# Last stage of a fused eight-core kernel: the second pair's steps placed a round apart, its picks and third layer ahead of the expert rounds, the output in thirds

**Profile.** One profiled execution on the slowest core, in us unless ns is written; L12 is line 12 of the kernel. 1 busy time (PEld: TensorE's weight loads), 2 busy tenths in 40 slices (PEclk: granted clock), 3 DMA queues, 4 the chain that ended last, 5 costly groups with the idle time before them and its releaser, 6 DMA issues. The chain is left out here.

```text
span 384.9 us, 7429 instructions; the slowest of 8 cores (379.7 to 384.9 us)
## 1 busy us (share of the span) xinstructions
PE 344.1 (89%) x2544; PEld 200.9 (52%) x2544; DVE 288.2 (75%) x661; ACT 235.1 (61%) x629; POOL 181.3 (47%) x198
## 2 busy tenths in 40 slices
PE   7888999897999999899998998899978689899994
PEld 3252333325666677667676676586545333443442
DVE  1667868896899899989898879999866553576332
ACT  1552321553799999779997996784614653446450
POOL 2097492180375447989698944987331100110000
PEclk9999959998899999989999999899999999999997
DMA  7994310380027301830166000000000007000700
GB/s 161 347 350 140 130 29 0 101 245 26 1 63 219 89 3 62 232 77 2 34 180 161 1 2 3 1 3 2 0 3 0 0 4 163 2 0 7 183 0 22
DMA packets 12874, 29.31 MB, mean 76 GB/s; under 512 B 3460, under 2 KB 9636, under 8 KB 12324
## 3 DMA queue, kind: packets, MB, share of 16 engines
q1 hardware_dynamic: 12836, 28.83, 26.4%
HBM read 23.66 MB, written 5.16 MB: 75 GB/s over the span
## 5 line engine op out<-in xcount | busy, mean ns | idle before, releaser
L1283 ACT ACTIVATE a_e<-a_s,a_nmx 128x384 f32<-128x384 f32 x192 | 110.6, 596 | 16.9 <-DVE a_nmx L1390 15.9
L1390 DVE TENSOR_REDUCE a_nmx<-a_s 128x1 f32<-128x384 f32 x192 | 96.5, 550 | 13.6 <-PE a_s L1090 13.3
L1100 PE MATMUL a_t<-w,a_e 128*128 128x128 f32 x576 | 80.0, 276 | 0.7 <-POOL a_e L1014 0.6
L1100 PEld LDWEIGHTS a_t<-w,a_e 128*128 128x128 f32 x576 | 68.3, 142 | 7.2 <-issue 1.3
L1014 POOL TENSOR_SCALAR a_e<-a_e,a_ratio 128x384 f32<-128x384 f32 x96 | 54.7, 589 | 36.5 <-DVE a_ratio L1400 36.1
L1283 ACT ACTIVATION_READ_ACCUMULATOR a_e<-a_s,a_nmx 128x1 f32 x192 | 42.0, 219 | 0.0
L2043 ACT ACTIVATE k_gl<-k_l 128x768 f32<-128x768 f32 x36 | 27.5, 808 | 23.3 <-PE k_l L1967 23.2
L1090 PE MATMUL a_s<-a_ke,a_qe 96*128 96x384 bf16 x96 | 26.7, 333 | 6.5 <-ACT a_e L1283 6.1
L1090 PE MATMUL a_s<-n_ke,n_qe 96*128 96x384 bf16 x96 | 26.9, 340 | 4.7 <-ACT a_e L1283 2.5
L1967 PE MATMUL k_l<-k_hTr,w 64*128 64x384 f32 x144 | 28.8, 513 | 2.6 <-ACT k_gl L2043 1.5
L1289 ACT COPY a_dt<-a_t 128x384 f32<-128x384 f32 x48 | 23.5, 490 | 9.8 <-PE a_t L1100 9.5
(11 more groups left out here) (403 smaller groups left out, 653.2 us busy)
## 6 DMA issues: line engine op xcount, KB each, us to landing
w<-pack_dram SPq DMA_DIRECT2D x1, 3478.0 KB, 27.9
n_scratch<-n_parts SPq DMA_DIRECT2D x12, 288.0 KB, 2.6
k_wb<-k_gates SPq DMA_DIRECT2D x8, 384.0 KB, 6.4
n_qe<-n_scratch SPq DMA_DIRECT2D x12, 192.0 KB, 3.4
n_ke<-n_scratch SPq DMA_DIRECT2D x12, 192.0 KB, 4.0
a_qe<-n_scratch SPq DMA_DIRECT2D x12, 192.0 KB, 3.7
a_ke<-n_scratch SPq DMA_DIRECT2D x12, 192.0 KB, 4.1
x_r<-x_dram SPq DMA_DIRECT2D x4, 512.0 KB, 10.2
```

Of the source, the lines that this page charges most:

```text
L1100: mm = pe.matmul(t_ps[at % 2][:, 128 * j:128 * j + 128], E[at % RING][:, m, 128 * j:128 * j + 128], W("ident"), start=(m == 0), stop=(m == ...
L1283: act.activation(E[at % RING][:, m, :], s_ps[u % 2][:, m, 0:L], ACT.Exp, bias=nmx[:, u % 4, m:m + 1], accum_out=z[n % 2][:, u, m:m + 1]).t ...
L1390: v.tensor_reduce(nmx[:, u % 4, m:m + 1], s_ps[u % 2][:, m, 0:L], AX_X, ALU.max, negate=True).then_inc(s["mx"], 1)
```

**Starting point.**

| what | value |
|---|---|
| time, median of 3 (lowest to highest) | 387.22 us (384.64 to 388.77) |
| profiled execution: its own time / span of its slowest core | 386.71 us / 384.9 us |
| spans of the 8 cores | 379.7 to 384.9 us |
| the last stage on the slowest core | 282.1 us to the end |
| TensorE / VectorE / ScalarE busy in 270 to 385 us | 98.59 / 62.74 / 50.35 us of 115 |
| granted clock of TensorE, 270 to 370 us / 370 to 385 us | 1.00 / 0.83 |
| last matmul ends, last addition starts, store is issued | 380.6 / 380.63 / 381.22 us |

**Computes.**

```python
h = h + _L0_ffn_ref(_layernorm(h), ...)   # shared MLP + 4 experts, top 2 picked and weighted
h = h + _L1_attn_ref(_layernorm(h), ...)  # gated operator, group norm, gate, output projection
h = h + _L1_ffn_ref(_layernorm(h), ...)   # shared MLP + 8 experts
return h

def _L0_ffn_ref(x, ...):
    all_out, shared = _experts_mlp(x, ...), _shared_mlp(x, ...)     # three layers each
    gates = softmax(x @ gW + gb)
    topv, topi = top_k(gates, 2)
    topw = softmax(topv)
    return shared + sum(take_along_axis(all_out, topi) * topw)

def _L1_attn_ref(x, ...):
    ...
    y = _group_norm(y, gn_weight, gn_bias)    # 64 groups of 64 channels: one channel each
    return (y * silu(x @ wg)) @ wo + bias

def _L1_ffn_ref(x, ...):
    shared = gelu(x @ W1s + b1s) @ W2s + b2s
    topw, topi = top_k(softmax(x @ Wr), 2)
    mask = one_hot(topi, 8) weighted by topw / sum(topw)
    h = gelu(einsum('bsd,edf->bsef', x, W1p) + b1p)     # 8 experts, 64 -> 256
    priv = einsum('bsef,efd->bsed', h, W2p) + b2p
    return shared + sum(priv * mask)
```

**Change tried.** In CHAINS the step `f_pick` is split into `f_p0` and `f_p1`, and these and `f_l3` of the second pair go from rounds 4 and 6 to the lead-in: a pick behind `r1_norm:0`, one behind `r1_logits:0`, and `f_l3:1` behind `x0:0 x1:0`. `r0_top:1` goes behind `g_out:0 f_l11:1 r1_ln:0`. `f_l3` has the output bank (`o`) instead of a slot. Among the rounds `r1_wt:0` moves from 4 to 2, `f_out:1` and `g_ln:1` from 7 to 3, the other steps of the gate block and the `r1_` steps as BESIDE shows. Unread transposes: 16 ahead of `g_norm:1` and 6 ahead of `g_norm:0` go; 6 ahead of `f_l21:1`, 3 ahead of `r1_norm:0` and one more ahead of `r0_norm:1` come. The last `x_out` has three banks, with the bias products ahead of the wait for the sum, and is added and stored in three parts, over two queues.

```diff
 CHAINS = """
-    r0_ln:1 f_l3:0 f_out:0 r0_hn:1 r0_norm:1 g_ln:0 r0_logits:1 f_l10:1 f_l12:1 g_hn:0 g_norm:0 r0_rank:1 g_gate:0 f_l20:1 r0_top:1
-    g_out:0 f_l11:1 r1_ln:0 f_l21:1 f_l22:1 r0_wt:1 r1_hn:0 r1_norm:0 r1_logits:0 x0:0 x1:0 r1_rank:0 r1_top:0
+    r0_ln:1 f_l3:0 f_out:0 r0_hn:1 r0_norm:1 g_ln:0 r0_logits:1 f_l10:1 f_l12:1 g_hn:0 g_norm:0 r0_rank:1 g_gate:0 f_l20:1 g_out:0
+    f_l11:1 r1_ln:0 r0_top:1 f_l21:1 f_l22:1 r0_wt:1 r1_hn:0 r1_norm:0 f_p0:1 r1_logits:0 f_p1:1 x0:0 x1:0 f_l3:1 r1_rank:0 r1_top:0
 """
-BESIDE = {4: "r1_wt:0", 5: "f_pick:1", 6: "f_l3:1", 7: "f_out:1 g_ln:1", 10: "g_hn:1 g_norm:1", 11: "g_gate:1", 12: "g_out:1 r1_ln:1",
-          16: "r1_hn:1 r1_norm:1", 17: "r1_logits:1 r1_rank:1 r1_top:1", 20: "r1_wt:1", UNITS + 5: "x_out:0"}
+BESIDE = {2: "r1_wt:0", 3: "f_out:1 g_ln:1", 6: "g_hn:1 g_norm:1", 8: "g_gate:1", 10: "g_out:1 r1_ln:1", 14: "r1_hn:1 r1_norm:1",
+          16: "r1_logits:1 r1_rank:1 r1_top:1", 20: "r1_wt:1", UNITS + 5: "x_out:0"}
...
+        final = [o_ps, a_ps[0], a_ps[1]]
+
+        def store_last(eng, j):
+
+            eng.wait_ge(s["x_sum"], j + 1)
+            eng.dma_start(out[B - PER:B].rearrange("b (j p) c -> p b j c", p=128)[:, :, j, :], by_image(PAIRS - 1)[:, :, j, :]).then_inc(stored, 16)
...
-                for p in range(PAIRS):
+                for p in range(PAIRS - 1):
                     sp.wait_ge(s["o_used"], O_AT["x_out", p, 0] + 1)
                     sp.dma_start(out[PER * p:PER * p + PER].rearrange("b (j p) c -> p (b j) c", p=128), tokens(p)).then_inc(stored, 16)
-                sp.wait_ge(stored, 16 * PAIRS)
+                for j in (0, 2):
+                    store_last(sp, j)
+                sp.wait_ge(stored, 16 * (PAIRS - 1 + NT))
...
-                BUSY = {("f_out", 0): 4, ("r0_norm", 1): 3, ("r0_logits", 1): 4, ("g_norm", 0): 6, ("g_gate", 0): 4, ("x1", 0): 0, ("g_norm", 1): 16}
+                BUSY = {("f_out", 0): 4, ("r0_norm", 1): 4, ("r0_logits", 1): 4, ("g_gate", 0): 4, ("f_l21", 1): 6, ("r1_norm", 0): 3}
...
-                        if n > 0 and step == "g_norm":
-                            pe.wait_ge(s["o_used"], O_AT["f_out", n, 0] + 1)
-                            keep_busy(BUSY[step, n], o_ps)
-                        else:
-                            keep_busy(BUSY[step, n], a_ps[0])
+                        keep_busy(BUSY[step, n], a_ps[0])
...
-                    if step == "f_pick":
+                    if step in ("f_p0", "f_p1"):
+                        q, at = int(step[-1]), L_AT[step, n, 0]
                         pe.wait_ge(s["picked"], 1)
                         used(pe, L_AT["r0_wt", n, 0])
-                        for q in range(2):
-                            at = L_AT[step, n, q]
-                            free_slot(pe, at)
-                            for i, rows in enumerate(QUARTERS):
-                                mm = pe.matmul(slot(at)[:, i, 0:L], pick0[rows, 128 * q:128 * q + 128], wTb[rows, :], start=True, stop=True)
-                            mm.then_inc(s["l_ps"], 1)
+                        free_slot(pe, at)
+                        for i, rows in enumerate(QUARTERS):
+                            mm = pe.matmul(slot(at)[:, i, 0:L], pick0[rows, 128 * q:128 * q + 128], wTb[rows, :], start=True, stop=True)
+                        mm.then_inc(s["l_ps"], 1)
                     if step == "f_l3":
...
-                        free_slot(pe, at)
+                        wait_for(pe, s["o_used"], O_AT[step, n, 0])
                         for i, rows in enumerate(HALVES):
-                            pe.matmul(slot(at)[rows, 0, 0:L], W("sw3"), h2[:, 2, i], start=True, stop=False)
+                            pe.matmul(o_ps[rows, 0:L], W("sw3"), h2[:, 2, i], start=True, stop=False)
...
-                    if step == "x_out":
+                    if step == "x_out" and n == PAIRS - 1:
+                        used(pe, L_AT["r1_wt", n, 0])
+                        wait_for(pe, s["o_used"], O_AT[step, n, 0])
+                        pe.wait_ge(s["a_used"], NE * PAIRS - 1)
+                        for j in range(NT):
+                            pe.matmul(final[j][:, 0:PER * C], wTf["r1"][n][:, tile_of(j)], W("bias1", rows=64), start=True, stop=False)
+                        pe.wait_ge(s["xsum"], NE * PAIRS)
+                        for j in range(NT):
+                            pe.matmul(final[j][:, 0:PER * C], xtotal[:, n, tile_of(j)], W("ident"), start=False, stop=True).then_inc(s["x_ps"], 1)
...
                     if step == "f_l3":
-                        at = L_AT[step, n, 0]
-                        act.wait_ge(s["l_ps"], at + 1)
-                        if n > 0:
-                            act.wait_ge(s["o_ps"], O_AT["f_out", n - 1, 0] + 1)
-                        act.copy(ftotal[:, :], slot(at)[:, 0, 0:L]).then_inc(use(at), 1)
+                        act.wait_ge(s["o_ps"], O_AT[step, n, 0] + 1)
+                        act.copy(ftotal[:, :], o_ps[:, 0:L]).then_inc(s["o_used"], 1)
...
+                store_last(act, 1)
...
-                    if step in ("f_out", "g_out", "x_out"):
+                    if step == "x_out" and n == PAIRS - 1:
+                        for j in range(NT):
+                            v.wait_ge(s["x_ps"], j + 1)
+                            v.tensor_tensor(by_image(n)[:, :, j, :], by_image(n)[:, :, j, :],
+                                            final[j][:, 0:PER * C].rearrange("p (i c) -> p i c", c=C), ALU.add).then_inc(s["x_sum"], 1)
+                    elif step in ("f_out", "g_out", "x_out"):
```

More of the change, by code:

```diff
@@ L1752, in token_stage @@
     L_AT = bank_users(ORDER, {"r0_norm": 1, "r0_wt": 1, "g_norm": 1, "r1_norm": 1, "r1_wt": 1, "g_gate": 1,
-                             "f_l10": 2, "f_l11": 2, "f_l12": 1, "f_l20": 1, "f_l21": 1, "f_l22": 1, "f_pick": 2, "f_l3": 1,
+                             "f_l10": 2, "f_l11": 2, "f_l12": 1, "f_l20": 1, "f_l21": 1, "f_l22": 1, "f_p0": 1, "f_p1": 1,
                              **{x: 1 for x in FIRST_LAYER}})
-    O_AT = bank_users(ORDER, {"r0_logits": 1, "r1_logits": 1, "f_out": 1, "g_out": 1, "x_out": 1})
+    O_AT = bank_users(ORDER, {"r0_logits": 1, "r1_logits": 1, "f_l3": 1, "f_out": 1, "g_out": 1, "x_out": 1})
     ROUTE = {"r0": (E0, "gw", "tie0", True), "r1": (E1, "wr", "tie1", False)}
@@ L1787, in token_stage @@
         out_ps = o_ps[:, 0:PT * C].rearrange("p (j i c) -> p i j c", i=PER, c=C)
-        s = signals(nc, ctx, "k_", "picked half gscale glo g_bias wp_zeros wp_ones l_ps o_ps o_used th y x_l2 a_used xsum w_dram" + " " + " ".join(
+        s = signals(nc, ctx, "k_", "picked half gscale glo x_ps x_sum g_bias wp_zeros wp_ones l_ps o_ps o_used th y x_l2 a_used xsum w_dram" + " " + " ".join(
                 [f"l_used{k}" for k in range(SLOTS)] + [f"wb{p}{g}" for p in range(PAIRS) for g in range(2)] +
@@ L1936, in _ @@
                         for i, rows in enumerate(HALVES):
-                            pe.matmul(slot(at)[rows, 0, 0:L], Wr("bias0", QUARTERS[i], 0, 64), wTf["r0"][n][QUARTERS[i], :], start=False, stop=False)
+                            pe.matmul(o_ps[rows, 0:L], Wr("bias0", QUARTERS[i], 0, 64), wTf["r0"][n][QUARTERS[i], :], start=False, stop=False)
                         for q in range(2):
                             if n > 0:
-                                used(pe, L_AT["f_pick", n, q])
+                                used(pe, L_AT[f"f_p{q}", n, 0])
@@ L1941, in _ @@
                             for i, rows in enumerate(HALVES):
-                                mm = pe.matmul(slot(at)[rows, 0, 0:L], W("ew3", 64 * q, 64), h2[:, q, i], start=False, stop=(q == 1))
-                        mm.then_inc(s["l_ps"], 1)
+                                mm = pe.matmul(o_ps[rows, 0:L], W("ew3", 64 * q, 64), h2[:, q, i], start=False, stop=(q == 1))
+                        mm.then_inc(s["o_ps"], 1)
                     if step == "f_out":
-                        used(pe, L_AT["f_l3", n, 0])
@@ L1978, in _ @@
                         mm.then_inc(s["x_l2"], 1)
-                    if step == "x_out":
+                    if step == "x_out" and n == PAIRS - 1:
[7 more added lines that the diff above has]
+                            pe.matmul(final[j][:, 0:PER * C], xtotal[:, n, tile_of(j)], W("ident"), start=False, stop=True).then_inc(s["x_ps"], 1)
+                    elif step == "x_out":
                         used(pe, L_AT["r1_wt", n, 0])
@@ L2022, in _ @@
                         if n > 0:
-                            act.wait_ge(s["l_ps"], L_AT["f_l3", n - 1, 0] + 1)
+                            act.wait_ge(s["o_ps"], O_AT["f_l3", n - 1, 0] + 1)
                         act.wait_ge(s["l_ps"], at + 1)
@@ L2071, in _ @@
                         top_two(v, s, stage, n, gb[stage], e, again, n + 1 - BEFORE[stage])
[L2072 to L2078, removed]
+                    if step in ("f_p0", "f_p1"):
+                        q, at = int(step[-1]), L_AT[step, n, 0]
```

(3 more changed lines are left out.)

**After the run.** The edit saved 2.7% of the run time.

The changed kernel takes 375.24 us (median of 5 runs, 374.60 to 378.35) against 387.40 us for the kernel before (now also 5 runs, 384.64 to 388.77): a ratio of 0.9731, 95% interval 0.9699 to 0.9764, or about 10.4 us less; the two medians lie 12.2 us apart. In a few executions, whatever the kernel, most cores of one die show a lower granted clock and the time is some per cent longer; ratios and means here leave these out.

What follows compares the result with a forecast made beforehand. TensorE was taken to bound the last stage, busy 98.59 of 115 us. Terms: 3.8 - 0.7 + 2.0 + 0.7 + 1.8 = 7.6 us, less 0.7 for unseen waits: 387.2 - 6.9 = 380.3 us, range 377.8 to 384.2.

Steps and rivals of the forecast that it cites:

- The waits: Last stage, TensorE: waits of 1.54, 0.51, 0.58 and twice 0.57 us go, 3.8 us in all.
- new waits: Last stage: about 0.7 us set against the gain, for x1 needing the second pick's slot (about 0.3) and r1_norm:1 nearing VectorE's chain.
- The 16 transposes: Ahead of g_norm:1: dropping them saves 2.0 us on TensorE; no wait replaces them, as three sums no longer precede g_hn.
- The lead-in: First pair's six unread transposes ahead of the gate block's norm go, at 0.12 us each: 0.7 us.
- The end: Behind the last sum: three products and a third of an addition, 1.5 us instead of 3.0; smaller stores 0.3; 1.8 us.
- an allowance for waits of the new order: Last stage: 0.7 us taken off the summed gain for waits of the new order that the forecast did not see.
- The strongest way to the other side: Rounds: TensorE idles, its clock falls for some 10 us, giving 390 us; slower by over 1% had chance 0.04.

**Why the forecast had the direction and missed the size.**

**The main cause: TensorE in the last stage waits far less, and spends less time on filling waits.** The last stage fell from 102.8 to 93.8 us on the slowest cores of the two profiles. TensorE was idle there for 9.7 us and is idle for 3.9 us now; 5.4 us of the difference lie ahead of the last second layer, and 12 unread transposes fewer, at 1.8 us for 16 of them, give 1.4 us. That is the 6.8 us by which the last second layer ends sooner. The other 2.1 us are the end.

**How it splits between the parts.** With the picks and the third layer ahead, the transposed gates a round earlier and the lead-in filled, all other steps as before, the last second layer ended 91.9 us after the stage's start instead of 94.8: 2.9 us. With everything it ends after 87.97: the other 3.95 us belong to the steps a round apart with their transposes gone and to the later `r0_top:1`. With the end by thirds alone what lies behind the last second layer fell from 7.9 to 5.9 us.

**The waits: right in kind, too small in sum.** The forecast counted 3.8 us of waits that go, and all of them went: 1.54 us for the first gelu, 0.51 us for the picks' slot, 0.58 us for the copy ahead of f_out, and 0.57 us each for the gate and the second routing. It missed a wait of 0.30 us between the two picks, which went too, and it set nothing for the picks' own products: the 0.67 us that they took among the dense rounds went, and in the lead-in, where waits take in part of them, they cost 0.26 us (the first expert layer started 23.77 us into the stage instead of 23.51 with the picks moved and the lead-in filled, the rest as before). And it charged 0.7 us for new waits; the only new one is 0.30 us, where x1 waits for the second pick's slot, as the forecast had said, and the wait ahead of the second routing's norm stayed at 0.20 us. Timeline of TensorE, kernel before, core 4, the second pick and the product behind the 16 transposes:

```profile
315.73 0.33 PE L1927 MATMUL k_l<-k_wTb,k_pick 32*128 32x384 bf16 x2 [0.30 <-ACT k_r1wTf L2010]
...
331.48 0.49 PE L1871 MATMUL k_l<-w,k_ghn 128*128 128x128 f32 x3
```

**The 16 transposes: near in size, and the reason as the traces show it.** The forecast gave 2.0 us for them, because VectorE no longer has three sums ahead of the normalization that they waited beside. The row of 1.97 us overlaps its neighbour: from its start to that of the next product it is 1.80 us (329.68 to 331.48), and that is what went. The run that only dropped them from the kernel before bore out that the place on VectorE is the condition: a wait of 1.58 us stood in their place, the clock fell behind it on most cores, and the stage became 0.6 us longer instead of 2 us shorter. In the changed kernel VectorE ends that normalization at 317.19 us and TensorE starts on it at 317.41 without a wait. The place of that step on VectorE was not changed by itself in any run; the traces alone give it as what let the transposes go.

**The lead-in: right.** The forecast gave 0.7 us for the first pair's six transposes ahead of the gate block's norm. That norm starts 0.72 us sooner in the stage (10.49 us after its start for 11.21). The first expert layer starts 0.44 us sooner, since the two picks stand ahead of it.

**The end: near.** Forecast 1.8 us, measured 2.0 to 2.1 us: 1.77 us for products and additions, where 1.5 had been expected, and 0.37 us for the store. The Trainium skill, "DMA: Bandwidth & Descriptors", section "Latency and other measured facts", speaks of a fixed cost of some 2 us on a transfer, mostly the round trip to memory; the trace agrees in so far as a third of the bytes in the last store took the tail of 3.7 us down to 3.3 and not to a third.

**The step that failed: the sum, by what was set against it and by two terms put at nothing.** The forecast took 6.9 us off; the stage gave 9.0. Of the 2.1 us that it was short, 0.7 us are an allowance for waits of the new order that nobody could point to, and none came; 0.4 us are the part of the charge for new waits that did not come; 0.4 us are the picks' products and 0.3 us the wait between them, both put at nothing; 0.3 us are the end. The transposes go 0.2 us the other way, and 0.2 us are not assigned.

**The range failed at a second step: the time ahead of the stage was taken as fixed.** A gain of 9.0 us would have given 378.2 us, inside the forecast range of 377.8 to 384.2. The first five runs had a median of 375.2 us, 3 us lower, and for that the forecast held nothing. No run shows a part of the diff that gives it. The stage starts at 276.9 to 282.1 us on the eight cores before and at 275.3 to 279.7 us after, though its program ahead of that is the same; core 4, the slowest before, had a granted clock of 0.83 from 40 to 70 us, where four other cores had 1.00. The same changed kernel measured again gave 378.3 us with a stage of 93.8 to 94.9 us, and the median of its nine runs is 378.2 us. Taken as the mean over the eight cores, which does not hang on the slowest one, the span fell from 381.6 us (26 executions of the kernel before whose spans are on record) to 372.7 us (nine of the changed kernel): 8.9 us, the gain of the stage and no more. The time is that of the slowest of eight cores, and which core meets how many falls of the clock ahead of the stage moves it by 2 to 3 us. That the first five fell on the low side is chance, as far as these runs tell.

**The strongest way to the other side did not come about, but its mechanism is real.** The forecast feared that the clock falls once transposes go and VectorE is held at the first sum by the broadcast of the gates. VectorE was held there, for 2.4 to 4.0 us, and TensorE did not wait for it. The clock kept its level behind the lead-in on seven of eight cores in one profile and on five in the other, and nine other transposes stand in the lead-in for it. Without these the clock fell on all eight cores and the stage took 1.0 us longer; with the picks moved into an unfilled lead-in it fell there on four cores, on two of them for some 10 us, and the kernel took 389.2 us against 387.2. The Trainium skill, "TensorE: Matmul & The Clock Gate", section "What's actually happening", says that the array's clock is halved by a gate that looks at how busy it has been; the traces agree, with products of 1.55 us for 0.86 us behind waits of 1.0 and 1.6 us.

**What stays open.** Of the 3.95 us of the later steps, 1.8 us are the 16 transposes, 1.1 us the two waits of 0.57 us and 0.7 us the lead-in, by the traces; how much of it hangs on the place of `r0_top:1` alone was not run, and 0.3 us are not assigned. The earlier `r1_wt:0` and the filled lead-in were run together only.

**What to carry to other kernels.**

Where one engine bounds a stage, move its ready work into its own waits and keep each dependent step a round behind the step that feeds it; count both the wait that goes and the length of the work that moves into it. Filler work that covers a wait can be dropped only after the wait itself has gone, and work moved next to a thin stretch may need filler ahead of it, or the clock gives the gain back. Look upstream at transfers as well: moving the picks alone brought TensorE's work forward onto a broadcast that had not landed, for 1.1 us or more on every core. And where the time is that of the slowest of eight cores, measure a change of one stage by the length of that stage on every core: here the stage gave 9.0 us both times on undisturbed cores, while the median time of one program moved by 3 us.

**What the runs showed of the hardware that was not expected.**

TensorE's granted clock fell to the lower level behind a lead-in in which no single wait was longer than 1.01 us. Timelines showed the same product at 0.87 and at 1.55 us in one program, and the fall lasted from about 3 us (on all eight cores, in the changed kernel without its nine transposes) to some 10 us (on two cores, with the picks alone). It is not the same from one execution to the next: behind the lead-in of the changed kernel it fell on one core in one profile and on three in the other, for some 1.1 us each. In the kernel before it fell on six of eight cores in the same place, and on five of them it cost 0.5 us or less. Timeline of TensorE, kernel before, core 0, the first expert layers:

```profile
302.63 2.93 PE L1967 MATMUL k_l<-k_hTr,w 64*128 64x384 f32 x8
305.73 1.75 PE L1967 MATMUL k_l<-k_hTr,w 64*128 64x384 f32 x8 [0.17 <-ACT k_gl L2043]
```

The first eight products take 2.93 us, where core 4 of the same execution took 1.56, and the wait for the gelu behind them is 0.17 us, where core 4 waited 1.54; the last second layer ended 95.1 us after the stage's start here and 94.8 us there. A slow clock inside a stretch that waits anyway hides in the idle time; the same slow clock costs in full once the stretch is filled with work.
